# Routed expert tiles: the gathered rows turned by SBUF transfers and VectorE instead of TensorE

### What is the reference?

```python
def _L0_ffn_ref(x, router_w, e_bias, gate_w, up_w, down_w, sh_gate_w, sh_up_w, sh_down_w):
    # E, K = 64, 8 experts, 8 per token; H, HS = 256, 1024; C = 512; 8192 tokens
    xf = x.reshape(Bq * Tq, Cq)
    shared = jax.nn.silu(xf @ sh_gate_w) * (xf @ sh_up_w) @ sh_down_w
    topk_idx, w = _route(xf, router_w, e_bias)
    fe = topk_idx.reshape(-1)
    order = jnp.argsort(fe, stable=True)
    tok = order // K
    sorted_x = xf[tok]
    group_sizes = jnp.bincount(fe, length=E).astype(jnp.int32)
    g = jax.lax.ragged_dot(sorted_x, gate_w, group_sizes)
    u = jax.lax.ragged_dot(sorted_x, up_w, group_sizes)
    h = jax.nn.silu(g) * u
    o = jax.lax.ragged_dot(h, down_w, group_sizes)
    o = o * w.reshape(-1)[order][:, None]
    routed = jnp.zeros_like(xf).at[tok].add(o)
    return (shared + routed).reshape(Bq, Tq, Cq)
...
x = x + _L0_ffn_ref(_L0_cond_ref(x, cond_512, ...), L0_ffn_router_w, ...)
```

### What does the change do?

The four transposes of the gathered rows leave TensorE. Rows of two tiles are gathered side by side into one buffer; then four transfers of SyncE's queue copy the pair inside SBUF, each taking one quarter of the columns (128 of 512) of all 128 partitions to 32 partitions. VectorE then transposes 32x32 blocks of a tile in one instruction into x_cols, from which ScalarE and VectorE make the high and low part (they read PSUM before). The dense stage writes the columns of y_rows in a permuted order to suit this. Gathers are issued up to seven tiles ahead (four before), the spreading six tiles behind the list loads, the weights four tiles behind them (two before).

```diff
-                    nc.scalar.copy(yrow[:, t % 2, :], misc[(t + 1) % 2][:]).then_inc(act_yrow, 1)
+                    nc.scalar.copy(yrow[:, t % 2, :].rearrange("p (a m r) -> p m a r", a=QD, m=KC),
+                                   misc[(t + 1) % 2][:].rearrange("p (m a r) -> p m a r", m=KC, a=QD)).then_inc(act_yrow, 1)
...
-            xg = [sb(f"x_rows{n}", [P, C], F32, LINE) for n in range(UN)]
+            xg = [sb(f"x_rows{n}", [P, 2, C], F32, LINE) for n in range(UN // 2)]
+            x_split = [sb(f"x_split{n}", [P, QD, 2, KC * SQ], F32, LINE) for n in range(UN // 2)]
+            x_cols = sb("x_cols", [P, KC, P], F32, LINE)
...
-            AHEAD = 2
+            AHEAD, BEHIND = UN, 6
...
+                def spread(j, v, g):
+
+                    for u in (2 * v, 2 * v + 1):
+                        sp.wait_ge(x_ld[u], 16 * (g + 1))
+                        sp.nop(nofuse=True)
+                    if not isinstance(j, int) or j >= UN:
+                        sp.wait_ge(dve_turned, j - 2)
+                        sp.nop(nofuse=True)
+                    for a in range(QD):
+                        sp.dma_start(x_split[v][a * SQ:(a + 1) * SQ, :, :, :].rearrange("c i u e -> c (i u) e"),
+                                     xg[v][:, :, a * P:(a + 1) * P]).then_inc(x_moved[v], 16)
...
                     load_list(n, u, g)
-                    if not isinstance(n, int) or n >= AHEAD:
-                        weights(n - AHEAD)
+                    if u % 2 == 0:
+                        spread(n - BEHIND, (u - BEHIND) % UN // 2, g + (u - BEHIND) // UN)
+                    weights(n - AHEAD, is_first)
...
                 def gather(g, u):
                     pool.wait_ge(dve_from, g * UN + u + 1)
                     pool.nop(nofuse=True)
-                    nc.gpsimd.indirect_dma_start(xg[u][:], None, y_rows,
+                    if some(g):
+                        pool.wait_ge(x_moved[u // 2], 16 * QD * g)
+                        pool.nop(nofuse=True)
+                    nc.gpsimd.indirect_dma_start(xg[u // 2][:, u % 2, :], None, y_rows,
...
-                    pool.wait_ge(pe_x, j + 1)
-                    gather(g + 1, u)
+                    gather(g + 1 + (u + 3) // UN, (u + 3) % UN)
...
-                def turn_x(j, u, g):
-
-                    pe.wait_ge(x_ld[u], 16 * (g + 1))
-                    for k in range(KC):
-                        last = nc.tensor.transpose(b_x[u % 2][:, k * P:(k + 1) * P].bitcast(F32R),
-                                                   xg[u][:, k * P:(k + 1) * P].bitcast(F32R), ident_r[:])
-                    last.then_inc(pe_x, 1)
...
                     gate_up(j, u, place)
-                    turn_x(j + 2, (u + 2) % UN, g + 1 if u >= UN - 2 else g)
...
-                    nc.scalar.copy(xp[0][:, u % 2, :, :].rearrange("p k t -> p (k t)"), b_x[u % 2][:]).then_inc(act_x, 1)
+                    nc.scalar.copy(xp[0][:, u % 2, :, :], x_cols[:]).then_inc(act_x, 1)
...
-                    sub_exact(nc, xp[1][:, u % 2, :, :].rearrange("p k t -> p (k t)"), b_x[u % 2][:],
-                              xp[0][:, u % 2, :, :].rearrange("p k t -> p (k t)")).then_inc(dve_x, 1)
+                    sub_exact(nc, xp[1][:, u % 2, :, :], x_cols[:], xp[0][:, u % 2, :, :]).then_inc(dve_x, 1)
+
+                def turn_x(j, u, g):
+                    dve.wait_ge(x_moved[u // 2], 16 * QD * (g + 1))
+                    if not isinstance(j, int) or j >= 1:
+                        dve.wait_ge(dve_x, j)
+                    nc.vector.transpose(x_cols[:].rearrange("p k (c i) -> p k i c", i=QD),
+                                        x_split[u // 2][:, :, u % 2, :].rearrange("p i (k r) -> p k i r", r=SQ)).then_inc(dve_turned, 1)
...
                     hidden(j, u)
                     x_low(j + 2, (u + 2) % UN)
-                    rows_from(j + 2 + UN, (u + 2) % UN, g + 2 if u >= UN - 2 else g + 1)
+                    rows_from(j + 2 * UN, u, g + 2)
                     if not isinstance(j, int) or j >= 1:
                         h_low(j - 1, (u - 1) % UN)
+                    turn_x(j + 3, (u + 3) % UN, g + (u + 3) // UN)
```

More of the change, by code:

```diff
@@ L57, in build @@
     FLD = 7
+    SQ = 32
+    QD = P // SQ
+    assert KC * SQ == P
     xf = x.rearrange("b l c -> (b l) c")
@@ L87, in build @@
         base0 = sb("base0", [P, E])
-        zrow = sb("zrow", [P, C])
         dense = ExitStack()
         sb = sb_in(dense)
+        zrow = sb("zrow", [P, C])
         sgw = [sb("sh_gate_h", [P, KC, HS], F32R), sb("sh_gate_l", [P, KC, HS], F32R)]
@@ L1037, in build @@
             hf = sb("e_hf", [P, 2, H], F32, LINE)
-            ident_r = sb("ident_r", [P, P], F32R, LINE)
             hp = [sb("e_h_h", [P, 2, KH, P], F32R, LINE), sb("e_h_l", [P, 2, KH, P], F32R, LINE)]
             og = [sb(f"o_rows{n}", [P, C]) for n in range(UN)]
-            b_gu, b_x, b_h, b_o = bank[0:2], bank[2:4], bank[4:6], bank[6:8]
+            b_gu, b_h, b_o = bank[0:2], bank[4:6], bank[6:8]
             tab_ld = sem("tab_ld")
@@ L1052, in build @@
             w_high = sem("w_high")
-            words, words_chain, ident_ok = sem("words"), sem("words_chain"), sem("ident_ok")
-            pe_x, act_x, dve_x = sem("pe_x"), sem("act_x"), sem("dve_x")
+            words, words_chain = sem("words"), sem("words_chain")
+            x_moved = [sem(f"x_moved{n}") for n in range(UN // 2)]
+            dve_turned, act_x, dve_x = sem("dve_turned"), sem("act_x"), sem("dve_x")
             pe_gu, act_gu, dve_gu = sem("pe_gu"), sem("act_gu"), sem("dve_gu")
@@ L1114, in load_list, with weights @@
                     sp.dma_start(entry(j, 0, 2), slots[bass.ds(off, P), :]).then_inc(list_ld[u], 16)
-                def weights(j):
-                    with sp.If(field(sp, j, 3, 1) > 0):
+                def spread(j, v, g):
[8 more added lines that the diff above has]
+                                     xg[v][:, :, a * P:(a + 1) * P]).then_inc(x_moved[v], 16)
+                def weights(j, is_first):
+                    with sp.If(is_first > 0):
                         order = field(sp, j, 1, E)
@@ L1134, in weights, with step @@
                                      down_w[bass.ds(e, 1)].rearrange("e (k p) h -> p (e k) h", p=P)).then_inc(raw_d_ld, 16)
-                def step(g, u):
+                def step(g, u, is_first):
                     n = g * UN + u
                     load_list(n, u, g)
-                    if not isinstance(n, int) or n >= AHEAD:
-                        weights(n - AHEAD)
[L1142 to L1147, removed]
+                    if u % 2 == 0:
+                        spread(n - BEHIND, (u - BEHIND) % UN // 2, g + (u - BEHIND) // UN)
+                    weights(n - AHEAD, is_first)
@@ new lines, in _ @@
+                for n in range(UN):
+                    load_list(n, n, 0)
+                    if n == 1:
+                        weights(0, field(sp, 0, 3, 1))
+                spread(0, 0, 0)
+                for n in range(UN, 2 * UN):
+                    load_list(n, n - UN, 1)
+                    if n == UN + 1:
+                        spread(2, 1, 0)
+                for n in range(1, UN):
+                    weights(n, field(sp, n, 3, 1))
+                for n in range(2 * UN, LISTS):
+                    load_list(n, n % UN, n // UN)
+                    if n % 2 == 0 and n > 2 * UN:
+                        spread(n - BEHIND, (n - BEHIND) % UN // 2, (n - BEHIND) // UN)
+                    weights(n - AHEAD, field(sp, n - AHEAD, 3, 1))
@@ L1148, in _ @@
                 last_turn = field(sp, 0, 5, NTURN - 1)
-                with sp.Fori(LISTS // UN, NTURN + 1) as g:
-                    with sp.If(last_turn >= g - 1):
+                sp.wait_ge(words, 1)
+                with sp.Fori(LISTS // UN, NTURN + 2) as g:
+                    with sp.If(last_turn >= g - 2):
+                        turn = Turn(sp, g - 1)
                         for u in range(UN):
[L1152 to L1159, removed]
+                            step(g, u, turn.first(u))
@@ L1160, in _ @@
+                spread(UN * last_turn + UN + 2, 1, last_turn + 1)
                 for u in range(UN):
-                    sp.wait_ge(list_ld[u], 16 * last_turn + (48 if u < 2 else 32))
+                    sp.wait_ge(list_ld[u], 16 * last_turn + 48)
                     sp.nop(nofuse=True)
@@ L1195, in _ @@
                 pool.wait_ge(tab_ld, 16)
-                for u in range(UN):
-                    gather(0, u)
+                for n in range(UN + 3):
+                    gather(n // UN, n % UN)
                 for u in range(UN):
@@ L1209, in _ @@
                 for u in range(UN):
-                    pool.wait_ge(x_ld[u], 16 * last_turn + 32)
+                    pool.wait_ge(x_ld[u], 16 * last_turn + (48 if u < 3 else 32))
                 for u in range(UN):
@@ L1265, in step @@
                         down(j - 2, (u - 2) % UN, turn.place(u - 2))
-                pe.wait_ge(ident_ok, 1)
```

(15 more changed lines are left out.)

### Where does the old version spend its time?

The page is one execution under the profiler, slowest core; times in us unless marked ns, Lnnn a source line. Parts: engine busy times, 40 slices in busy tenths (PEclk is TensorE's granted clock), DMA queues, the critical chain, the costliest instruction groups (busy, mean ns, idle before and its releaser), DMA issues.

```text
span 3921.6 us, 92670 instructions
## 1 busy us (share of the span) xinstructions
PE 3835.7 (98%) x19160; PEld 3181.5 (81%) x19161; DVE 1691.1 (43%) x4076; ACT 1507.7 (38%) x3339; POOL 1922.1 (49%) x1598
## 2 busy tenths in 40 slices
PE   7999999999999969999999999999999999999998
PEld 5888888888888858888888888888888888888886
DVE  4655555555555633333333333333333333333343
ACT  3222222222222224444444444444444444444444
POOL 1353343333343425555555555555555555555554
PEclk9999999999999989999999999999999999999999
DMA  5121122121222136666676676767676776777776
GB/s 183 44 66 44 44 60 50 51 59 44 52 58 44 34 88 113 113 138 120 114 143 114 114 145 113 143 115 145 113 145 113 144 144 113 145 145 144 145 144 128
DMA packets 296940, 409.20 MB, mean 104 GB/s; under 512 B 116137, under 2 KB 151345, under 8 KB 296817
## 3 DMA queue, kind: packets, MB, share of 16 engines
q0 software_dynamic: 135872, 280.60, 38.9%
q1 hardware_dynamic: 160946, 127.03, 12.5%
HBM read 228.29 MB, written 179.19 MB: 104 GB/s over the span
## 4 chain that ended last, share of the span: by engine, by line
PE 62%; issue 1%; DVE 0%; DVEq 0%; ACT 0%; SPq 0%; ACTq 0%; DMA 0%; POOLq 0%; POOL 0%
PE bank L1232 37%; PE bank L1250 18%; PE bank L1223 4%; PE bank L1241 3%; DVE w_dn_l L30 0%; SPq L1068 0%; DVEq L1079 0%; DMA trow<-tile_table 0%; DVE turns L1444 0%; ACT w_gu_h L1320 0%; ACTq L1068 0%; DMA lists<-slot_list 0%; POOL out_dram L1185 0%; ACT x_h L1294 0%; POOLq L1068 0%
## 5 line engine op out<-in xcount | busy, mean ns | idle before, releaser
L1185 POOL DMA_INDIRECT out_dram<-o_rows,to_row x532 | 862.0, 1620 | 930.1 <-issue 775.5
L425 POOL DMA_INDIRECT slot_list<-ent,pos x512 | 505.3, 987 | 820.6 <-PE bank L451 377.1
L1398 DVE TENSOR_TENSOR e_hf<-bank,e_sg 128x256 f32<-128x256 f32 x532 | 225.6, 424 | 1554.2 <-ACT e_sg L1300 1132.2
L1232 PE MATMUL bank<-w_gu_h,x_h 128*128 x2128 | 831.5, 391 | 10.1 <-DVE x_l L30 5.2
L1232 PE MATMUL bank<-w_gu_h,x_l 128*128 x2128 | 830.7, 390 | 0.0
L1232 PE MATMUL bank<-w_gu_l,x_h 128*128 x2128 | 828.9, 390 | 0.0
L1169 POOL DMA_INDIRECT x_rows<-y_rows,from_row x536 | 535.7, 999 | 213.9 <-issue 128.3
L1300 ACT ACTIVATE e_sg<-bank 128x256 f32<-128x256 f32 x532 | 204.4, 384 | 833.2 <-PE bank L1232 833.2
L1232 PEld LDWEIGHTS bank<-w_gu_h,x_h 128*128 128x128 f32 x2128 | 399.9, 188 | 102.2 <-issue 18.9
L1232 PEld LDWEIGHTS bank<-w_gu_h,x_l 128*128 128x128 f32 x2128 | 399.9, 188 | 83.2
L1232 PEld LDWEIGHTS bank<-w_gu_l,x_h 128*128 128x128 f32 x2128 | 400.1, 188 | 82.3
(11 more groups left out here) (244 smaller groups left out, 5992.2 us busy)
## 6 DMA issues: line engine op xcount, KB each, us to landing
xin<-in_x_dram SPq DMA_DIRECT2D x16, 1024.0 KB, 6.2
y_rows<-yrow SPq DMA_DIRECT2D x64, 256.0 KB, 3.2
stage_d<-in_x_dram SPq DMA_DIRECT2D x16, 1024.0 KB, 8.7
out_dram<-stage_d SPq DMA_DIRECT2D x16, 1024.0 KB, 8.9
raw_gu<-in_L_ffn_gate_w_dram SPq DMA_DIRECT2D x29, 512.0 KB
raw_gu<-in_L_ffn_up_w_dram SPq DMA_DIRECT2D x29, 512.0 KB
raw_d<-in_L_ffn_down_w_dram SPq DMA_DIRECT2D x29, 512.0 KB
lists<-slot_list SPq DMA_DIRECT2D x538, 1.0 KB
```

Of the source, the lines that this page charges most:

```text
L425: nc.gpsimd.indirect_dma_start(slots, bass.IndirectOffsetOnAxis(ap=pos[v][:, t, k:k + 1], axis=0), ent[v][:, t, k, :], None).then_inc(scat ...
L1185: nc.gpsimd.indirect_dma_start(out, bass.IndirectOffsetOnAxis(ap=to_row[u][:].bitcast(U32), axis=0), og[u][:], None, compute_op=ALU.add).t ...
L1232: last = nc.tensor.matmul(b_gu[u % 2][:], xp[a][:, u % 2, k, :], wgu[b][:, bass.ds(place, 1), k, :].rearrange("p a n -> p (a n)"), start=( ...
L1398: nc.vector.tensor_tensor(hf[:, u % 2, :], b_gu[u % 2][:, H:2 * H], sg[:, u % 2, :], ALU.mult).then_inc(dve_gu, 1)
```

### How fast was the old version?

| | |
|---|---|
| time, median of 3 | 3920.26 us (3920.18 to 3921.72) |
| profiled execution, time and span | 3923.24 us, 3921.6 us |
| TensorE busy | 3835.7 us, 98% of the span |
| VectorE, ScalarE busy | 1691.1 us (43%), 1507.7 us (38%) |
| GpSimd busy | 1922.1 us (49%) |
| granted TensorE clock, mean | 0.992 |

### What did the forecast say?

TensorE was taken to bound the routed stage; 0.29 us less per tile over 532 tiles, 154 us, took 3920 to 3766 us; 30 us added for weight loads and the first tile gave 3800 us, 8 in 10 between 3757 and 3960.

### Faster or slower?

Faster: a run takes 0.88% less time than it did.

The changed kernel takes 3891.93 us (median of 10 runs, 3883.45 to 3899.64), the kernel before 3921.46 us beside it: a ratio of 0.9912, 95% interval [0.9896, 0.9928]. It is faster by 0.9%, about 30 us, where the forecast had 120 us. The two profiled executions (3923.24 and 3886.09 us) lie 37 us apart.

What follows compares the result with a forecast made beforehand.

Steps and rivals of the forecast that it cites:

- TensorE's part: Routed stage: removing four transposes from TensorE saves 0.29 us per tile, all on the path, 154 us over 532 tiles.
- The DMA sum: Routed stage, per tile: 51.3 us present queue work plus 17.7 us spreading, 69.0 us over 16 engines, is 4.31 us.
- the doubt about it: Transfers inside SBUF, 0.262 MB per tile in 512-byte packets, were the doubtful term, leaving DMA engines nearly full.
- the allowance of 30 us: Added for spreading delayed behind expert weight loads beyond what gathers' lead absorbs, and for the first tile's extra transfer: 30 us.
- the spreading behind the weights in one queue: When an expert's weights load, transfers inside SBUF wait behind them in the same queue; covered by the 30 us added.
- The estimate of 0.7 us for VectorE's transpose: One 128x512 transpose takes some 0.7 us, raising VectorE from 1.7 to 2.4 us per tile, far below 4.36 us.
- The fear of ending slower: Spreading's 512-byte packets cost 26.5 us per tile; DMA engines bound at 4.86 us, kernel 4032 us; chance of slower 0.18.

### Why was the prediction half right?

**TensorE's part was right.** The forecast was that the four transposes on TensorE cost 0.29 us per tile and that all of it lies on the path, 154 us. The distance between tiles fell from 4.65 to 4.33 us, 170 us over the routed stage.

**The DMA sum was nearly right, and so was the doubt about it.** The forecast had 4.31 us of DMA time per tile against 4.36 us of TensorE's. The measured share of 0.92 over 800 us and 174 tiles is 4.2 us per tile. The added transfers took about 16 us of engine time per tile instead of 17.7 us, and in a quiet stretch of 80 us TensorE was busy all the time beside a share of 0.93. With the same transfers added to the kernel before, where nobody needs them, the share was 0.91 too and the kernel lost only 0.6%. What little room is left, 4.2 of 4.33 us, may add to the stalls; no run shows it alone.

**The step that failed is the allowance of 30 us** for what the gathers' longer lead doesn't take up when an expert's weights are loaded, and for the start. It measured 120 us of added stalls (the sum of what the distances between tiles exceed 4.33 us by), with 13 us more at the start and end of the stage. That is the main cause of the outcome: 170 us gained on the pace, 120 us given back in some sixteen places, five sixths of it where the weights of two experts are loaded close together. The lead of seven tiles was taken for slack. It is none, since the new path is part of a loop: a scatter lands and lets SyncE load a list; behind the list load SyncE issues the transfers inside SBUF; these land and release a gather's buffer; and behind that gather, in GpSimd's order, stands the scatter of four tiles later. In the quiet stretch that was followed, its round took 17.36 us where four tiles take 17.33 us. So the loop makes no delay good, and over the routed stage the transfers landed a median 0.6 us before the transpose that reads them; a delay anywhere soon stands before VectorE, which works in order, and then before TensorE.

What delays it, as far as runs take it apart:

- Halving the bytes of the transfers inside SBUF, with the same issues and waits, cut the stalls from 126 to 63 us and the time from 3892 to 3822 us, the largest gain of any single change. The transfers landed 0.7 us sooner after their issue, gathers and scatters 0.4 us sooner, and the lead, from landing to the start of the transpose that reads them, grew from 0.6 to 4.9 us (medians), which fits a round that is now a little shorter than four tiles and gains its lead turn by turn.
- SyncE's stream is the next. Before, SyncE waited 1031 us in all for scatters before list loads, time in which nothing else needed it; after, 236 us. Issuing four transfers takes it 2.7 us, and the start of an expert about 4 us more (5.75 us from the transfers to the next list load with an expert's weights issued between them, against a median of 1.7 us). With seven eighths of the weights' bytes left out, it still issued the transfers 10.7 and 12.3 us apart where 8.66 us is the pace, and 109 us of stalls stayed. Putting the transfers ahead of the list load, which waits for a scatter, by itself took 27 us of stalls away, 3860 us, and raised the lead to 3.5 us.
- The weights' bytes are worth about 17 us of stalls and 26 us of time (3866 us without seven eighths of them), and SyncE's wait for the landing of the expert before about 17 us in the time (3875 us without it), 2 us in the stalls of the trace. The forecast's picture, the spreading behind the weights in one queue, is there, 8.1 us to land in one place instead of 4.5 us, but a small part.
- VectorE needs 5.66 us for a step in which it also splits an expert's weights. At the old pace of 4.65 us such steps cost 5.2 us and hardly counted; at 4.33 us each costs 1.3 us, up to 38 us for 29 experts, an estimate from these numbers. With half the bytes, cutting the transpose as well from 1.08 to 0.40 us took only 8 us off (3822 to 3814 us).

These shares overlap and don't add up to 126 us. Still open is how much of the path's lateness is SyncE's own time, how much the landing of scatters and gathers, and how much nearly full DMA engines. Moving the weight loads to ScalarE was to show the first, but held up ScalarE itself (4218 us).

**The estimate of 0.7 us for VectorE's transpose was wrong:** it takes 1.08 us. By its sizes, 395 ns for 128 columns and 1083 ns for 512, a further column costs 1.8 ns, while the subtraction of the low part costs 1.1 ns (415 ns for 256, 691 ns for 512). The Trainium skill, "Vector Engine (DVE) Microarchitecture Reference", section 3.8, has the transpose sustain one element per cycle and lane; this float32 transpose, strided on both sides, runs at 0.6 of the subtraction's rate and doesn't bear that out. What of it is due to the strides was not tested. It cost little in the end, since VectorE bounds only the steps with a split.

**The fear of ending slower didn't come true.** It needed packets of 512 bytes to cost half as much again as their bytes say. With them the hardware queue moved 61.16 MB in 30.2% of 16 x 800 us, 63 us per MB, against 67.5 us per MB before.

### What carries over to other kernels?

When work moves from the bounding engine to a path of transfers, count the round of its buffers, from the gather through every queue and in-order stream back to the buffer's release, and compare it with the tiles that the buffers cover: a lead of seven tiles made no delay good with a round of four tiles that took as long as TensorE's four. Then list what the issuing engine does per step in microseconds, waits included, and put what the critical loop needs ahead of what waits for something slow. Bursts at group boundaries, which the old pace hid (weight loads, splitting), come out at the new one and have to be summed apart.

### What was not expected of the hardware?

- A 128 KB transfer inside SBUF costs SyncE 0.64 us to issue, a group of four 2.7 us, and the group lands 4.5 us after the end of the last issue (median; middle half 4.1 to 4.8 us) with the DMA engines busy 92% of the time.
- DMA engines at a share of 0.91 in the routed stage slowed a kernel that had slack by 0.6%. The share doesn't tell the bytes: the changed kernel moved 190 GB/s at a mean share of 0.92, and up to 401 GB/s in slices of 0.35 us with the engines busy 90% of the time or more, right after a weight load (2486 to 2500 us).
- With more instructions in ScalarE's loop the queue of instruction transfers went from 52 packets to 706, and some 50 turns of four tiles lost 1.3 us at their start; that the one causes the other was not tested apart.
